# A graph network on one core: four gather buffers in the last stage, and a semaphore for each buffer of the first stores

## The chip, the core and the metric

The kernel runs on one core of a Trainium2 chip. Time is the device time of one execution in microseconds (us), lower is better. The core has five engines, each with its own instruction queue: PE (matrix products), DVE (vector work), ACT (activations), POOL (here it only issues indirect transfers) and SP (here it only issues plain transfers). They are ordered against each other by semaphores alone.

## The reference

Nodes carry rows of 128 numbers, and 12,500 edges, sorted by destination, carry a source, a destination and two types. Cut to what matters:

```python
h = relu(layernorm(x))
x = x + first_layer(h)     # per type (5): h[src] @ W, summed over equal destinations, divided by a count
h = relu(layernorm(x))
# twice: 16 types, each matrix a mix of 8 matrices; the messages are normed by a count
agg = segment_sum(norm * (x @ W[type])[src], dst)
x_  = leaky(layernorm(agg + x @ root + bias))      # x_ is the next layer's x
out = x + x_                                       # after the second of these layers
```

Every one of the 50,000 rows goes through both layers ("dense" work); only rows that are a destination of an edge get messages.

## The kernel before

The rows are worked in 100 dense tiles of 500 rows, the edges in NG = 25 groups of GE = 500 edges. A group has number i, buffer q = i % 2, and k = i // 2. The stages follow each other:

- **P**: for each group DVE finds where equal destinations run (`contb`) and which types hold (`hotb`); SP stores both to memory (`store_runs`, into `cont_dram` and `mask_dram`), to be loaded again later as rows that all partitions share (`load_edges`). Dense tiles run beside it. The order of one group on PE, ACT and DVE is written out by hand in `ORDER_P`; `C0` is the start of a group on DVE.
- **A**: POOL gathers the rows of sources and destinations from `x` into `gat`; the first layer and two tables (`tab1`, `tab2`) result. `ORDER_A` sets the order. POOL first stores and looks up node numbers (`node_row`, `found`), which needs nothing of the other engines' work in P.
- **B**: first half of the messages, out of `tab1`, beside the last dense tiles (`ORDER_B`).
- **C**: second half, out of `tab2` (`ORDER_C`): PE turns the gathered rows (`N0`, `turn_rows`), DVE scales them (`scaled`), PE multiplies by eight matrices (`M`), DVE sums along runs (`V0`), adds and norms (`U`), and adds the result to the row of `x` in `x1b` (`U9`); POOL scatters `x1b` to `out` (`O0`).

What sets the order around the change:

- `gat` is a tile of [125, 2, 8, 128]. In stages B and C only the first four of the eight rows of each q are used, so there are two buffers; in stage A the last four hold the destinations' rows.
- In stages B and C `gather_m` gathers group i + 3 at step `I0` of group i. It is four indirect transfers, and waits until PE has turned the group that had the buffer (`m_gT[q]`). PE turns group i + 2 in group i and waits for its gather (`g_s[q]`). On POOL a gather stands ahead of the scatter of the same step.
- `x1b` has two buffers. SP loads group i + 1 into it (`load_x1`) when the scatter of group i - 1 has landed (`st_out`).
- In stage P the first two groups' stores count on one semaphore, `st_first`; later ones on `st_runs[q]`. DVE reuses the buffer q at `C0`.

```python
done = st_first if type(i) is int and i < 2 else st_runs[q]      # SP, store_runs
elif i > 1:
    dve.wait_ge(st_first, 64)                                    # DVE, C0 of groups 2 and 3
reuse(pool, m_gT[q], k + (uses(q) if l else 0))                  # POOL, gather_m
pe.wait_ge(g_s[q], (k + 1 + (1 + l) * uses(q)) * 64)             # PE, N0
```

Loops: SP, DVE, ACT and PE run most groups in hardware loops, two groups in a pass (`each_group`) or four (`each_four`), with the first and last groups written out; POOL's program is written out for all groups.

Of the kernel before, what the change touches and what calls it, by code (L numbers as in the profile page):

```python
# [36 lines left out]
TG = 4  # L37
NT = E // P
NG = NT // TG
# [16 lines left out]
def gnn_kernel(nc, x, src, dst_ext, dst_both, et_both, et5, w0, b0, v1, comp1, root1, bias1, g1, be1,  # L56
               v2, comp2, root2, bias2, g2, be2, out):
    ctx = ExitStack()
    with ctx:
# [3 lines left out]
        def sem(name):  # L63
            return ctx.enter_context(nc.semaphore(name))
# [128 lines left out]
        coef_now, coef_turned, coef_ready = sem("coef_now"), sem("coef_turned"), sem("coef_ready")  # L193
        st_first = sem("st_first")
        st_runs = [sem("st_runs0"), sem("st_runs1")]
# [15 lines left out]
        g_s = [sem("g_s0"), sem("g_s1")]  # L211
        g_d = [sem("g_d0"), sem("g_d1")]
        ld_e = [sem("ld_e0"), sem("ld_e1")]
        ld_x1 = [sem("ld_x10"), sem("ld_x11")]
# [114 lines left out]
        def message_group(kind, i, k, q):  # L329

            return ahead2(i, k, q) if kind == "N" else ahead(i, k, q)

        def uses(q):

            return (NG + 1) // 2 if q == 0 else NG // 2
# [30 lines left out]
        def _(sp):  # L366
# [41 lines left out]
            def store_runs(i, q):  # L408
                done = st_first if type(i) is int and i < 2 else st_runs[q]
                sp.dma_start(cont_dram[:, bass.ds(i * GE, GE)], contb[0:1, q, :]).then_inc(done, 16)  # L410
                sp.dma_start(mask_dram[:, bass.ds(i * GE, GE)], hotb[64:64 + BLK, q, :]).then_inc(done, 16)
# [8 lines left out]
            def pass_p(i, k, q, four):  # L420
                if not is_last(i):
                    sp.wait_ge(dve_const, 1)
                    reuse(sp, cnt_hot, i)
                    load_count(i + 1, 1 - q)
                if type(i) is not int or i > 0:
                    if is_last(i):
                        sp.wait_ge(cnt_hot, i)
                    store_runs(i - 1, 1 - q)
                if type(i) is int and i == 3:
                    sp.wait_ge(st_first, 64)  # L430
                    load_edges(0, 0)
                    load_edges(1, 1)
                ((last, _, _),) = steps_p(i, k, q, four)
                store_out(last)
# [88 lines left out]
        def _(pool):  # L523
# [76 lines left out]

            def gather_m(tab, i, k, q, l):
                pool.wait_ge(slots_ready, 1)
                reuse(pool, m_gT[q], k + (uses(q) if l else 0))
                gather(i, q, 0, tab, sidx, g_s)
# [4 lines left out]
            pool.wait_ge(t_x1[1], uses(1))  # L609
            gather_m(tab1, 0, 0, 0, 0)  # L610
            gather_m(tab1, 1, 0, 1, 0)
            gather_m(tab1, 2, 1, 0, 0)

            def pass_b(i, k, q):
                for x_ in ORDER_B:
                    if x_[0] == "I" and ahead3(i, k, q):
                        gather_m(tab1, *ahead3(i, k, q), 0)

# [11 lines left out]

            gather_m(tab2, 0, 0, 0, 1)
            gather_m(tab2, 1, 0, 1, 1)
            gather_m(tab2, 2, 1, 0, 1)
            for par in range(2):
                pool.wait_ge(d_st[par], MOVED * (NI // 2))

            def pass_c(i, k, q):
                for x_ in ORDER_C:
                    if x_[0] == "I" and ahead3(i, k, q):
                        gather_m(tab2, *ahead3(i, k, q), 1)  # L640
                    elif x_[0] == "O":
                        scatter(i, k, q)
# [195 lines left out]
        def _(pe):  # L838
# [133 lines left out]

            def messages(x_, group, l):
                if group is None:
# [3 lines left out]
                if x_[0] == "N":  # L978
                    if j == 0:
                        pe.wait_ge(g_s[q], (k + 1 + (1 + l) * uses(q)) * 64)  # L980
                        reuse(pe, m_t if l else m_g, i)
                        turn_rows(turn_bank, gat[:, q, :, :]).then_inc(m_gT[q], 1)
                elif j < B1 + LEAD:
# [27 lines left out]
            def two_halves(order, l):  # L1011
                for x_ in stream("N", 3) + stream("M", B1 + LEAD):
                    messages(x_, (0, 0, 0), l)
                for x_ in stream("N", 3):
                    messages(x_, (1, 0, 1), l)

                def one(i, k, q, four=None):
                    for x_ in order:
                        if x_[0] in "XYZ":
                            dense(x_, steps_b(i, k, q, four))  # L1020
                        elif x_[0] in "MN":
                            messages(x_, message_group(x_[0], i, k, q), l)
                        elif x_[0] == "U":
                            edge_rows(x_, i, k, q, l)
                if l:
                    each_group(pe, one, 3)
                else:
                    each_four(pe, one, 2, 7)

# [9 lines left out]
        def _(dve):  # L1039
# [139 lines left out]
            def pass_p(i, k, q, four):  # L1179
                n = i + 1  # L1180
                for x_ in ORDER_P:
# [3 lines left out]
                    elif (kind, j) == ("C", 0):  # L1185
                        dve.wait_ge(ld_cnt[q], (k + 1) * 112)
                        if type(i) is not int or i > 3:
                            dve.wait_ge(st_runs[q], (k - 1) * 32)
                        elif i > 1:
                            dve.wait_ge(st_first, 64)  # L1190
                        v.tensor_tensor(contb[:, q, :], dstb[:, q, 1:GE + 1], dstb[:, q, 0:GE], ALU.is_equal)
# [222 lines left out]
```

## Time and profile before

| what | value |
|---|---|
| median of 3 runs | 1575.21 us (1570.63 to 1578.38) |
| the profiled execution | 1570.59 us, its span in the trace 1568.8 us |
| PE busy in the span | 1198.3 us (76%) |
| DVE busy | 1196.1 us (76%) |
| ACT busy | 949.0 us (60%) |
| POOL busy | 936.2 us (60%) |
| moved by transfers | 270.69 MB, 173 GB/s on average |

Shares over the whole span mix four stages with different limits, so the stages have to be read one by one. Times of day in the rows are us from the start of the span. A busy time of POOL counts the call that issues an indirect transfer, not the transfer itself; "idle before <-X" names what ended an engine's idle time, and "issue" means that nothing in the profile was waited for.

### The profile page before, as it was taken

The page shows a single profiled execution, that of the slowest core. Times are in us where ns is not written, and L with a number is a line of the kernel's source. Part 1 is how long each engine was busy: PE and PEld are TensorE (multiplying, and loading weights), DVE is VectorE, ACT ScalarE, POOL GpSimd, SP SyncE. Part 2 cuts the span into 40 slices and gives each one's busy share as a digit, 9 for nine tenths or more (in the row PEclk, how much of TensorE's full clock was granted, in tenths as well). Part 3 has the DMA queues.
Part 4 walks back from the last instruction along what each step waited for, and adds up shares of the span by engine and source line. Part 5 has one row for each costly group of instructions (what it writes and reads, how often), then busy time and mean ns, then how long its engine had stood idle before and what let it go on. Part 6 is the DMA issues. An engine that isn't in the chain of part 4 may idle for free.

```text
span 1568.8 us, 25887 instructions
## 1 busy us (share of the span) xinstructions
PE 1198.3 (76%) x5882; PEld 841.5 (54%) x5882; DVE 1196.1 (76%) x3160; ACT 949.0 (60%) x3701; POOL 936.2 (60%) x713
## 2 busy tenths in 40 slices
PE   2567677677776777777775899999996887888875
PEld 2556566466665666656654565666663343444432
DVE  5588788877778777787775799999996666777774
ACT  2566666588888888888885566666774121212221
POOL 6868678676666764444512644444431677888773
PEclk9688888788788887888787899999998888999997
DMA  4355454355655555555545788888887578788771
GB/s 120 60 111 100 93 99 100 72 145 141 152 141 138 147 145 145 144 136 148 142 126 156 222 265 273 255 274 261 272 270 237 157 219 227 234 235 234 231 231 42
DMA packets 243215, 270.69 MB, mean 173 GB/s; under 512 B 54002, under 2 KB 210666, under 8 KB 243164
## 3 DMA queue, kind: packets, MB, share of 16 engines
q10 hardware_dynamic: 65920, 127.25, 26.6%
q1 hardware_dynamic: 130844, 110.68, 26.6%
q0 software_dynamic: 46400, 32.22, 9.7%
q8 instruction: 16, 0.26, 0.1%
q14 instruction: 35, 0.29, 0.1%
HBM read 191.99 MB, written 77.97 MB: 172 GB/s over the span
## 4 chain that ended last, share of the span: by engine, by line
PE 23%; ACT 21%; DMA 15%; issue 14%; DVE 13%; POOL 9%; SPq 4%; ACTq 1%; DVEq 1%; POOLq 0%
PE bank L990 8%; ACT sq_d L664 7%; DMA xin<-in_x 7%; PE bank L868 5%; PE bank L852 5%; POOL gat L548 5%; POOL out L626 4%; DMA gat<-tab,sidx 4%; DMA mask_dram<-hotb 4%; PE bank L857 3%; ACT ne L673 2%; ACT fd L685 2%; ACT nd L673 2%; ACT sq_e L664 2%; ACT mv_d L657 2%
## 5 line engine op out<-in xcount | busy, mean ns | idle before, releaser
L548 POOL DMA_INDIRECT gat<-tab,sidx x200 | 293.9, 1469 | 285.9 <-PE bank L852 131.0
L990 PE MATMUL bank<-scaled,wt 128*128 128x500 f32 x800 | 396.0, 616 | 17.6 <-DVE scaled L1317 17.6
L852 PE MATMUL bank<-ident,nd 125*128 125x125 f32 x1200 | 228.4, 322 | 187.0 <-DVE nd L1114 168.1
L548 POOL DMA_INDIRECT gat<-in_x,gidx x200 | 251.6, 1258 | 198.2 <-DVE x1e L1276 129.8
L1317 DVE TENSOR_TENSOR scaled<-fe,coefb 128x1000 f32<-128x1000 f32 x200 | 236.9, 1195 | 86.2 <-PE bank L990 72.3
L852 PEld LDWEIGHTS bank<-ident,nd 125*128 125x128 f32 x1200 | 160.0, 165 | 248.8 <-DVE nd L1114 153.9
L664 ACT ACTIVATE sq_d<-bank 125x128 bf16<-125x128 f32 x800 | 208.9, 275 | 123.2 <-PE bank L868 113.3
L990 PEld LDWEIGHTS bank<-scaled,wt 128*128 128x128 f32 x800 | 144.5, 201 | 126.1 <-issue 79.2
L664 ACT ACTIVATE sq_e<-bank 125x128 bf16<-125x128 f32 x300 | 77.4, 268 | 184.3 <-PE bank L857 180.0
L685 ACT ACTIVATE fd<-bank,ln 128x500 f32<-128x500 f32 x200 | 152.4, 762 | 54.3 <-PE bank L852 53.7
L1119 DVE SCALAR_TENSOR_TENSOR zd<-fd 128x500 f32<-128x500 f32 x200 | 134.9, 675 | 55.2 <-ACT fd L685 55.1
L664 ACT ACTIVATION_READ_ACCUMULATOR sq_d<-bank 125x1 f32 x800 | 164.8, 206 | 0.0
L673 ACT ACTIVATE nd<-xin,mv_d 125x128 f32<-125x128 f32 x400 | 163.8, 483 | 1.5 <-DVE mv_d L1109 1.5
L626 POOL DMA_INDIRECT out<-x1b,tidx x100 | 126.8, 1268 | 59.9 <-DVE x1b L1348 31.4
L567 POOL DMA_INDIRECT node_row<-tidx x100 | 133.2, 1332 | 43.8 <-issue 43.8
L575 POOL DMA_INDIRECT found<-node_row,gidx x100 | 128.0, 1280 | 38.7 <-issue 34.8
L1114 DVE TENSOR_TENSOR nd<-bank,mv_d 125x512 f32<-125x512 f32 x200 | 138.4, 692 | 6.9
L685 ACT ACTIVATE te<-bank,ln 128x500 f32<-128x500 f32 x75 | 55.0, 764 | 136.8 <-PE bank L852 136.8
L868 PEld LDWEIGHTS bank<-wt,zd 128*125 128x125 f32 x800 | 133.8, 235 | 5.5
L868 PE MATMUL bank<-wt,zd 128*125 128x128 f32 x800 | 131.0, 318 | 0.0
L1103 DVE RECIPROCAL mv_d<-mv_d 125x4 f32<-125x4 f32 x300 | 51.5, 172 | 98.4 <-ACT mv_d L657 98.1
L868 PEld LDWEIGHTS bank<-wt,fd 128*125 128x125 f32 x800 | 116.6, 208 | 10.8 <-issue 6.5
(136 smaller groups left out, 2076.5 us busy)
## 6 DMA issues: line engine op xcount, KB each, us to landing
coefb<-coef_dram ACTq DMA_DIRECT2D x50, 2000.0 KB, 12.2
xin<-in_x ACTq DMA_DIRECT2D x96, 250.0 KB
out<-outr SPq DMA_DIRECT2D x100, 224.0 KB
own_dram<-fo SPq DMA_DIRECT2D x50, 250.0 KB, 7.4
own<-own_dram SPq DMA_DIRECT2D x50, 250.0 KB
tab<-ne SPq DMA_DIRECT2D x50, 224.0 KB
tab<-ye SPq DMA_DIRECT2D x50, 224.0 KB
x_dram<-x1e SPq DMA_DIRECT2D x25, 224.0 KB
```

Of the source, the lines that this page charges most:

```text
L548: pool.indirect_dma_start(out=gat[:, q, j0 + j, :], out_offset=None, in_=tab, in_offset=bass.IndirectOffsetOnAxis(ap=idx[:, i, j:j + 1], a ...
L567: pool.indirect_dma_start(out=node_row, out_offset=bass.IndirectOffsetOnAxis(ap=tidx[:, i, j:j + 1], axis=0), in_=tidx[:, i, TG + j:TG + j ...
L626: pool.indirect_dma_start(out=out, out_offset=bass.IndirectOffsetOnAxis(ap=tidx[:, i, j:j + 1], axis=0), in_=x1b[:, q, j, :], in_offset=No ...
L664: t = nc.scalar.activation(sq[:, j, :], b[0:P, j * D:(j + 1) * D], ACT.Square, accum_out=mv[:, j, SUM:SUM + 1])
L673: t = nc.scalar.activation(dst[:, j, :], rows[:, j, :], ACT.Identity, bias=mv[:, j, SHIFT:SHIFT + 1], scale=mv[:, j, INV:INV + 1])
L685: nc.scalar.activation(dst, src_, ACT.Identity, bias=ln[:, 2 * l + 1:2 * l + 2], scale=ln[:, 2 * l:2 * l + 1]).then_inc(done, 1)
L852: t = nc.tensor.transpose(b[:, j * P:(j + 1) * P], rows[:, j, :], ident[0:P, 0:P])
L868: t = nc.tensor.matmul(o, cols[:, e], wt[:, l, 0, :], start=False, stop=last and more is None)
L990: nc.tensor.matmul(msg_bank[q][:, 0:GE], wt[:, l, 1 + b, :], scaled[:, b % NS, :], start=(b == 0), stop=(b == B1 - 1)).then_inc(m_mm, 1)
L1114: v.tensor_tensor(dst[:, :, :], rows4(b), mv[:, :, INV:INV + 1].to_broadcast([P, TG, D]), ALU.mult).then_inc(done, 1)
L1119: v.scalar_tensor_tensor(dst, t_, SLOPE, t_, ALU.mult, ALU.max).then_inc(done, 1)
L1317: v.tensor_tensor(scaled[:, b % NS:b % NS + PAIR, :], fe[:, q, :].unsqueeze(1).to_broadcast([128, PAIR, GE]), coefb[:, q, b:b + PAIR, :], ...
```

## The change

In stage C `gat` is used as four buffers: group g has the half `g % 4 // 2` of row q = g % 2 (`gathered`). POOL gathers groups 0 to 3 at once, without a wait for stage C's own turns, and then group i + 4 at step `I0` of group i (`gather_last`). Each buffer has its own semaphore (`g_m`), and PE waits on that. Since a buffer's number is i % 4, PE runs stage C with `each_four` (2 groups first, 4 passes of four, 7 at the end), as it does stage B, where it ran `each_group` with 2 first, 10 passes of two and 3 at the end. In stage P `st_first` becomes a pair, one for each q, and each wait asks for its own buffer's stores.

```diff
-        st_first = sem("st_first")
+        st_first = [sem("st_first0"), sem("st_first1")]
+        g_m = [sem(f"g_m{b}") for b in range(4)]
+        def gathered(b):
+            return gat[:, b % 2, b // 2 * TG:b // 2 * TG + TG, :]
             def store_runs(i, q):
-                done = st_first if type(i) is int and i < 2 else st_runs[q]
+                done = (st_first if type(i) is int and i < 2 else st_runs)[q]
                 if type(i) is int and i == 3:
-                    sp.wait_ge(st_first, 64)
-                    load_edges(0, 0)
-                    load_edges(1, 1)
+                    for half in range(2):
+                        sp.wait_ge(st_first[half], 32)
+                        load_edges(half, half)
...
-            def gather_m(tab, i, k, q, l):
+            def gather_m(tab, i, k, q):
                 pool.wait_ge(slots_ready, 1)
-                reuse(pool, m_gT[q], k + (uses(q) if l else 0))
+                reuse(pool, m_gT[q], k)
                 gather(i, q, 0, tab, sidx, g_s)
...
-            gather_m(tab2, 0, 0, 0, 1)
-            gather_m(tab2, 1, 0, 1, 1)
-            gather_m(tab2, 2, 1, 0, 1)
+            def gather_last(g):
+                q = g % 2
+                pool.wait_ge(m_gT[q], uses(q) + (g // 2 - 1 if g > 3 else 0))
+                for j in range(TG):
+                    pool.indirect_dma_start(
+                        out=gathered(g % 4)[:, j, :], out_offset=None, in_=tab2,
+                        in_offset=bass.IndirectOffsetOnAxis(ap=sidx[:, g, j:j + 1], axis=0),
+                    ).then_inc(g_m[g % 4], 16)
+            for g in range(4):
+                gather_last(g)
             for par in range(2):
                 pool.wait_ge(d_st[par], MOVED * (NI // 2))
             def pass_c(i, k, q):
                 for x_ in ORDER_C:
-                    if x_[0] == "I" and ahead3(i, k, q):
-                        gather_m(tab2, *ahead3(i, k, q), 1)
+                    if x_[0] == "I" and i + 4 < NG:
+                        gather_last(i + 4)
                     elif x_[0] == "O":
                         scatter(i, k, q)
...
                     if j == 0:
-                        pe.wait_ge(g_s[q], (k + 1 + (1 + l) * uses(q)) * 64)
+                        if l:
+                            f, c = four
+                            f, b = (f + 1, c - 4) if c > 3 else (f, c)
+                            pe.wait_ge(g_m[b], (f + 1) * 64)
+                        else:
+                            b = q
+                            pe.wait_ge(g_s[q], (k + 1 + uses(q)) * 64)
                         reuse(pe, m_t if l else m_g, i)
-                        turn_rows(turn_bank, gat[:, q, :, :]).then_inc(m_gT[q], 1)
+                        turn_rows(turn_bank, gathered(b)).then_inc(m_gT[q], 1)
...
-                if l:
-                    each_group(pe, one, 3)
-                else:
-                    each_four(pe, one, 2, 7)
+                each_four(pe, one, 2, 7)
...
-                            dve.wait_ge(st_first, 64)
+                            dve.wait_ge(st_first[q], 32)
```

How the instructions stand on the engines is shown at three places; line numbers of the changed kernel are some 10 to 18 higher. First DVE in stage P, at the start of group 2, before and after.

```order
L1209 COPY cnt_all<-bank3 125x88 [waits cnt_summed]
L1146 TENSOR_TENSOR outr<-xin,bank2 125x512 [waits d_back]
L1191 TENSOR_TENSOR contb<-dstb 128x500 [waits st_first,ld_cnt0]
L1192 TENSOR_SCALAR hotb<-et5b,relno 128x500
L275 ISA [waits d_x0]
```

```order
L1224 COPY cnt_all<-bank3 125x88 [waits cnt_summed]
L1161 TENSOR_TENSOR outr<-xin,bank2 125x512 [waits d_back]
L1206 TENSOR_TENSOR contb<-dstb 128x500 [waits st_first0,ld_cnt0]
L1207 TENSOR_SCALAR hotb<-et5b,relno 128x500
L276 ISA [waits d_x0]
```

Nothing moved there; the wait names the semaphore of its own buffer. Next POOL at the start of stage C, before and after; the rows left out are the three further calls of each gather.

```order
L548 DMA gat<-tab2,sidx 125x128 [waits slots_ready,m_gT0,st_zn,st_zs]
...
L548 DMA gat<-tab2,sidx 125x128 [waits m_gT1,slots_ready]
...
L548 DMA gat<-tab2,sidx 125x128 [waits m_gT0,slots_ready]
...
L548 DMA gat<-tab2,sidx 125x128 [waits slots_ready,m_gT1,d_st1,d_st0]
...
L626 DMA out<-x1b,tidx 50000x128 [waits m_out]
```

```order
L639 DMA gat<-tab2,sidx 125x128 [waits m_gT0,st_zn,st_zs]
...
L639 DMA gat<-tab2,sidx 125x128 [waits m_gT1]
...
L639 DMA gat<-tab2,sidx 125x128 [waits m_gT0]
...
L639 DMA gat<-tab2,sidx 125x128 [waits m_gT1]
...
L639 DMA gat<-tab2,sidx 125x128 [waits m_gT0,d_st1,d_st0]
...
L630 DMA out<-x1b,tidx 50000x128 [waits m_out]
```

Five gathers now stand ahead of the first scatter instead of four, and the wait for the dense stores (`d_st`) stands at the fifth. From there on gathers and scatters alternate as before. Last PE in stage C, in the second group, around the turn of group 3, before and after.

```order
L857 MATMUL bank<-ident,msg 125x128 [waits m_out,m_sum]
L857 MATMUL bank<-ident,msg 125x128 x3
L990 MATMUL bank<-scaled,wt 128x500 [waits m_sc]
L852 MATMUL bank<-ident,gat 128x125 [waits m_t,g_s1]
L852 MATMUL bank<-ident,gat 128x125 x3
```

```order
L869 MATMUL bank<-ident,msg 125x128 [waits m_out,m_sum]
L869 MATMUL bank<-ident,msg 125x128 x3
L1008 MATMUL bank<-scaled,wt 128x500 [waits m_sc]
L864 MATMUL bank<-ident,gat 128x125 [waits m_t,g_m3]
L864 MATMUL bank<-ident,gat 128x125 x3
```

The order of PE's work is the same; the turn waits on the semaphore of one of four buffers.

## Rows read from the trace of the kernel before

**Rows 1.** Busy us (and instructions) by engine, first scatter to last gather of C.
```profile
core 0: us, PE busy (x) PEld busy (x) DVE busy (x) ACT busy (x) POOL busy (x), PEclk, DMA share, GB/s
1242.18:1523.50 281.32, 235.13 (x724) 116.19 (x723) 202.99 (x257) 60.33 (x232) 223.23 (x168) 0.92 0.79 228
```

**Rows 2.** Groups by line, same stretch, POOL: count, busy us, mean ns, idle before.
```profile
L548 POOL DMA_INDIRECT gat<-tab,sidx x84 | 115.7, 1377 | 25.6 <-issue 25.6
L626 POOL DMA_INDIRECT out<-x1b,tidx x84 | 107.5, 1280 | 37.9 <-issue 24.6 <-DVE x1b L1348 13.3
```

**Rows 3.** Waits, same stretch: who for whom, us in total, times, longest.
```profile
PE bank L852 <- DMA gat<-tab,sidx: 37.1, 18, 4.4
...
POOL out L626 <- DVE x1b L1348: 13.3, 6, 5.7
```

**Rows 4.** Timeline of POOL in stage C: start, us, call [idle before].
```profile
1206.80 1.21 POOL L548 DMA_INDIRECT gat<-tab,sidx  x1 [48.84 <-DMA tab<-ye]
...
1230.31 1.21 POOL L548 DMA_INDIRECT gat<-tab,sidx  x1 [4.07 <-PE bank L852]
...
1242.18 1.22 POOL L626 DMA_INDIRECT out<-x1b,tidx  x1 [5.74 <-DVE x1b L1348]
...
1521.99 1.21 POOL L548 DMA_INDIRECT gat<-tab,sidx  x1 [0.30 <-issue]
...
1528.11 1.19 POOL L626 DMA_INDIRECT out<-x1b,tidx  x1 [0.30 <-issue]
```

**Rows 5.** The chain that ended last, two pieces: start, us, what.
```profile
59.32 5.08 DMA mask_dram<-hotb
...
1521.99 8.12 DMA gat<-tab,sidx
```

**Rows 6.** Timeline of DVE, the sums of the last three groups (22, 23, 24).
```profile
1536.27 0.69 DVE L1348 TENSOR_TENSOR x1b<-x1b,bank 125x512 f32<-125x512 f32 x1 [0.28 <-PE bank L857]
...
1546.33 0.69 DVE L1348 TENSOR_TENSOR x1b<-x1b,bank 125x512 f32<-125x512 f32 x1 [0.80 <-PE bank L857]
...
1557.28 0.69 DVE L1348 TENSOR_TENSOR x1b<-x1b,bank 125x512 f32<-125x512 f32 x1 [1.31 <-PE bank L857]
```

**Rows 7.** SP and x1b: SP's waits, a reload's issue, landings of its transfers.
```profile
SPq L503 <- DMA out<-x1b,tidx: 270.9, 23, 20.1
...
1531.78 0.32 SPq L503 DMA_DIRECT2D x1b<-x_dram  x1
...
DMA to landing us min/median/max: 2.9/4.5/6.9
```

**Rows 8.** Timeline of DVE in stage P, around group 2.
```profile
53.93 0.68 DVE L1146 TENSOR_TENSOR outr<-xin,bank 125x512 f32<-125x512 f32 x1
64.49 0.72 DVE L1191 TENSOR_TENSOR contb<-dstb 128x500 bf16<-128x500 int32 x1 [9.89 <-DMA mask_dram<-hotb]
...
74.89 0.67 DVE L1191 TENSOR_TENSOR contb<-dstb 128x500 bf16<-128x500 int32 x1
```

**Rows 9.** Timeline of SP in stage P, the mask stores of groups 0 and 1.
```profile
48.99 0.49 SPq L411 DMA_DIRECT2D mask_dram<-hotb  x1
...
59.32 0.30 SPq L411 DMA_DIRECT2D mask_dram<-hotb  x1
```

**Rows 10.** Timeline, start of stage A: group 2's gather on POOL, its reader on DVE.
```profile
305.50 1.21 POOL L548 DMA_INDIRECT gat<-in_x,gidx  x1 [0.30 <-issue]
...
310.04 1.21 POOL L548 DMA_INDIRECT gat<-in_x,gidx  x1 [0.30 <-issue]
...
328.10 0.86 DVE L1093 BATCH_NORM_STATS2 st_e<-gat 125x6 f32<-125x128 f32 x4
```

**Rows 11.** Timeline of POOL, two of its four "issue" gaps above 1 us.
```profile
105.14 1.20 POOL L567 DMA_INDIRECT node_row<-tidx  x1 [7.97 <-issue]
...
769.88 1.29 POOL L548 DMA_INDIRECT gat<-in_x,gidx  x1 [9.88 <-issue]
```

**Rows 12.** Busy us by engine in stage B (columns as in rows 1).
```profile
866.00:1197.00 331.00, 321.44 (x1538) 200.60 (x1539) 306.45 (x643) 222.95 (x891) 145.54 (x92) 0.99 0.84 260
```

More of the change, by code:

```diff
@@ L609, in _ @@
             pool.wait_ge(t_x1[1], uses(1))
-            gather_m(tab1, 0, 0, 0, 0)
-            gather_m(tab1, 1, 0, 1, 0)
-            gather_m(tab1, 2, 1, 0, 0)
+            gather_m(tab1, 0, 0, 0)
+            gather_m(tab1, 1, 0, 1)
+            gather_m(tab1, 2, 1, 0)
             def pass_b(i, k, q):
@@ L616, in pass_b @@
                     if x_[0] == "I" and ahead3(i, k, q):
-                        gather_m(tab1, *ahead3(i, k, q), 0)
+                        gather_m(tab1, *ahead3(i, k, q))
             every_group(pass_b)
@@ L971, in _, with messages @@
             each_group(pe, pass_a)
-            def messages(x_, group, l):
+            def messages(x_, group, l, four):
                 if group is None:
@@ L1012, in two_halves, with one @@
                 for x_ in stream("N", 3) + stream("M", B1 + LEAD):
-                    messages(x_, (0, 0, 0), l)
+                    messages(x_, (0, 0, 0), l, (0, 0))
                 for x_ in stream("N", 3):
-                    messages(x_, (1, 0, 1), l)
-                def one(i, k, q, four=None):
+                    messages(x_, (1, 0, 1), l, (0, 1))
+                def one(i, k, q, four):
                     for x_ in order:
@@ L1021, in one @@
                         elif x_[0] in "MN":
-                            messages(x_, message_group(x_[0], i, k, q), l)
+                            messages(x_, message_group(x_[0], i, k, q), l, (four[0], four[1] + 2))
                         elif x_[0] == "U":
                             edge_rows(x_, i, k, q, l)
-                if l:
-                    each_group(pe, one, 3)
-                else:
-                    each_four(pe, one, 2, 7)
+                each_four(pe, one, 2, 7)
             pe.wait_ge(coef_ready, NG)
```

## The prediction

> **What bounds the kernel now.** The kernel has four stages in time: P (run lengths and dense tiles, to about 293 us), A (edges and tables), B (first message half) and C (second message half, with the scatters, from 1206.80 to the end). I read the busy time by stretch first. From the first scatter to the last gather of stage C, 281.32 us, no engine is full: PE 235.13, DVE 202.99, POOL 223.23, and the 16 DMA engines 0.79 [rows 1]. POOL's figure is too small, though. Grouped by line, its 168 calls there (84 gathers, 84 scatters) average 1377 and 1280 ns, and in front of almost every one stands an "issue" gap, 25.6 us over 84 gathers and 24.6 us over the scatters: 0.30 us each, in which POOL waits for nobody [rows 2]. One group of four gathers and four scatters thus holds POOL for 4 x (1.377 + 0.305) + 4 x (1.280 + 0.30) = 6.7 + 6.3 = 13.0 us. POOL is the pace of stage C; its only real waits are those for DVE's sum x1b, 13.3 us in 6 waits [rows 3], of which 5.74 us lie before the first scatter [rows 4]. PE in turn waits 37.1 us for gathers in 18 waits [rows 3]. Where nothing is gathered any more, the sums x1b come at 1536.27, 1546.33 and 1557.28, so PE, DVE and ACT need 10.1 to 10.9 us a group [rows 6]: less than POOL's 13.0.
>
> In stage P the waits of DVE show one that stands apart. The previous sum for the output ends at 53.93 + 0.68 = 54.61, and the next group's first operation starts at 64.49 after 9.89 us for the store of mask rows; the group behind it starts at 74.89 without a wait [rows 8].
>
> **Part 1, one semaphore for each buffer of the first runs' stores.** The old wait asks group 2 for 64, the stores of groups 0 and 1 together, though it reuses the buffer of group 0 only. The mask store of group 0 is issued at 48.99, that of group 1 at 59.32 [rows 9], and the chain of waits gives the latter 5.08 us to land [rows 5]. With the same 5.08 us the store of group 0 has landed at 54.07, before 54.61: group 2 starts at 54.61 and saves 9.88 us. Group 3 then starts 74.89 - 64.49 = 10.4 us later, at 65.0, and wants the store of group 1, landed at 64.40. SP issues the same transfers in the same order; what it issues after the third group's output hangs on DVE and moves with it. Bounds: if the store of group 0 took the 8.12 us of the slowest landing among my rows [rows 5], it would land at 57.1 and 7.4 us would be left; more than 9.89 cannot be had.
>
> Does the rest of stage P and A follow? PE, ACT and DVE do, since each hangs on the others. POOL doesn't: it works through its node-row calls by itself and reaches the gather of group 2 at 305.50, whose fourth call starts at 310.04 [rows 10]. That doesn't move. DVE reads this gather at 328.10 [rows 10], and would then at 318.22. Even with a landing of 8.12 us [rows 5] the data are there at 318.16. So I take no loss here; the cover is thin, though, and without it the price is what POOL is late, at most those 9.9 us.
>
> **Part 2, four buffers and gathers four groups ahead.** Removed: at the start of stage C POOL waits 4.07 us for PE to turn group 1 out of its buffer, before the gather of group 3 [rows 4]. Now groups 0 to 3 go out at once, from 1206.80; the gather of group 3 starts at 1230.31 - 4.07 = 1226.24, ends 6.1 us later, as it did, and group 4 follows until 1239.1. The first scatter waits for x1b at 1242.18 as before, so 6.7 us of gathers are now hidden in what was idle time.
>
> Moved: the last gather (group 24) stands in front of the scatter of group 20, no longer of 21. Before, from 1242.18 to 1521.99 + 1.21 = 1523.20 [rows 4], 281.0 us, POOL did 21 gather groups and 21 scatter groups, and waited 13.3 - 5.74 = 7.6 us; so a pair is (281.0 - 7.6) / 21 = 13.02 us. After, it does 20 of each: 260.4 us if it never waits. That is 20.6 us less.
>
> Does it wait? The scatter of group i comes at 1242.2 + 13.0 i at the earliest; x1b at 10.9 us a group is always there before it. What can then hold the sums is no longer the gather alone but the buffer x1b, of which there are two: its reload for group i+2 waits until the scatter of group i has landed. SP waits 270.9 us in all on that already [rows 7]. From the end of one scatter group (1528.11 + 1.19 = 1529.30 [rows 4]) to the issue of the reload at 1531.78 are 2.5 us, the second issue some 0.6, the landing 2.9 to 6.9, median 4.5 [rows 7]: 6 to 10 us. POOL comes back to the scatter of group i+2 only after 6.7 + 6.3 + 6.7 = 19.7 us. So POOL goes on without waits, and PE, DVE and ACT idle behind the reload instead of behind the gather.
>
> After the last gather the same work is left as before: its landing (8.12 us from the last call, [rows 5]), then three groups at 10 to 11 us, the last scatter and its landing; 1568.8 - 1523.20 = 45.6 us. The sum for group 22 may come a little later, since its reload waits for the scatter of 20 to land: 6.3 + 8 us behind the last gather and 0.69 for the sum give 15.0, where it was 1536.27 + 0.69 - 1523.20 = 13.8 [rows 6]. So 0 to 1.3 us are lost, and I take 0.6. Stage C: 20.6 - 0.6 = 20.0 us less.
>
> Edits at nothing: the wait of POOL for the tables' index drops out, but the 0.30 us gap stands before calls with and without waits. The wait for the dense stores moves from the fourth to the fifth gather; it was over by 1230.31, and the fifth now starts at 1232.4. PE issues the same matmuls; only its waits name other semaphores, and it loops over four groups four times where it looped over two groups ten times. If its longer code had a price, the nearest rows are POOL's unexplained gaps of 7.97 and 9.88 us [rows 11]; in stage B PE runs such a loop already, and is busy 321.44 of 331.00 us [rows 12]. I take 0.
>
> **The sum.** 9.9 + 20.0 = 29.9 us. The profiled execution took 1570.59, which becomes 1540.7. The median of the runs shown is 4.6 above it; 1575.21 - 29.9 = 1545.3.
>
> **Rivals.** (a) Transfers set the pace of stage C, not POOL: the DMA engines are at 0.79 there, and the gathers land 8.12 us after their last call. Then a group keeps its 281.0 / 21 = 13.38 us, only the one pair saved at the start counts (13.4 us), and the gain is 13.4 + 9.9 = 23.3: 1552. Against it: POOL's calls follow each other at the fixed 0.30 us, whatever is in flight. The Trainium skill, page "DMA: Bandwidth & Descriptors", section "Issuing engines are not separate DMA queues", says that transfers of all issuing engines interleave on the same 16 DMA engines; by that rule an earlier gather merely shares them with the coefficient loads, and the time would be that of (a). The trace shows room, not a full queue, at that share.
>
> (b) The gain of stage P doesn't get through, because POOL's fixed time at 305.50 holds the first groups of stage A: 20.0 us remain, 1555.
>
> (c) Stage C gains nothing, because the reload of x1b gives back what the gather no longer takes: 9.9 us remain, 1565.
>
> (d) Slower: the reload becomes the ring that sets the pace. From the scatter of i to that of i+2 pass the reload R, the step from sum to scatter (1242.18 less the sum's end, about 1 us) and 6.3 us of calls, for two groups. This sets the pace from R = 2 x 13.0 - 7.3 = 18.7 us on; to eat 29.9 us in 20 groups it must reach 21.7. At R = 25 a group takes 16.2 us, 64 more in all, and the kernel ends at 1609. For it: SP's waits are all there already. Against it: R is 6 to 10.
>
> (e) The longer code on PE stalls: 13 copies of the group's body instead of 7, six more, at 7.97 to 9.88 us each 48 to 59 us, which gives 1593 to 1605. On the Trainium skill's page "Runtime: NRT & Kernel Launch", section "Instruction fetch mechanics", a taken branch out of the resident code forces a fetch before execution goes on, which is a mechanism for such a stall. PE's stretch in stage B doesn't show one.
>
> **How the numbers follow.** Forecast (1540 to 1550) 0.66; (a) 0.12; (b) 0.08; (c) 0.05; (d) 0.04; (e) 0.05. The range leaves out (c), (d) and (e), 14 in 100, and the edges of the forecast: its lower end is the forecast with runs at the level of the profiled execution (1540.7) less 3.7 for POOL calls nearer their 1.21 us; the upper end is (b) and 3 us. So 1537 to 1558. About 0.5% is what a measurement of this kernel can tell from no change. Faster by more: 0.66 + 0.12 + 0.08 + 0.05 = 0.91; within: 0.03, an (e) with fewer stalls; slower: 0.06, the rest of (d) and (e).
>
> **What would show it.** In the profile after: no wait of DVE for the mask store at group 2, and stages A and B some 10 us earlier throughout, with no new wait of DVE for the gather of group 2; in stage C POOL without a wait of more than 0.7 us between the first scatter and the last gather, that stretch at 260 us, the wait before the first scatter down to about 3 us, PE's wait for gathers smaller, and DVE waiting at x1b for its reload. After the last gather, 45 to 47 us to the end. I am wrong if the pair on POOL comes at 13.4 us or more, if stage A begins earlier but ends where it did, or if PE shows gaps that no semaphore explains.

## The result and the profile after

The changed kernel takes 1556.18 us, the median of 4 runs (1555.88 to 1561.68), beside 1576.8 for the kernel before in the same rounds: ratio 0.9883 (95% interval 0.9845 to 0.9921). On the 1575.21 us that the forecast started from this is 0.9883 x 1575.21 = 1556.8, so the change took 18.4 us off. A later set gave 0.9874 (0.9843 to 0.9904), 1556.96 us. The forecast was 1545.3, so 11.5 us of the 29.9 did not come. The profiled execution took 1556.09 us, its span 1554.3. Line numbers move: L1191 to L1206, L1348 to L1363, L626 to L630, L998 to L1016; the gather of stage C, L548, is now L639.

From the first scatter to the end of the last gather, by engine (columns as in [rows 1]), and then POOL's calls there, by line (as in [rows 2]):

```profile
1237.40:1504.82 267.42, 217.08 (x703) 104.83 (x702) 194.81 (x249) 58.80 (x229) 218.94 (x160) 0.92 0.80 233
```
```profile
L630 POOL DMA_INDIRECT out<-x1b,tidx x80 | 109.6, 1370 | 26.1 <-issue 23.2 <-DVE x1b L1363 3.0
L639 POOL DMA_INDIRECT gat<-tab,sidx x80 | 109.3, 1367 | 24.4 <-issue 24.1 <-DVE x1b L1363 0.3
```

The stretch has 160 calls where it had 168: one pair has gone. But a scatter call takes 1370 ns where it took 1280. A pair (four gather calls and four scatter calls, with their gaps) is 267.42 / 20 = 13.37 us, not the 13.02 of the forecast. And POOL does not wait: most of the 3.0 us for x1b lie before the first scatter, and behind it no gap is longer than 0.31 us. The waits of the other engines there, in us in all, times and longest, as in [rows 3]:

```profile
PE bank L1016 <- DMA own<-own_dram: 42.0, 8, 9.5
DVE x1b L1363 <- DMA x1b<-x_dram: 39.9, 13, 9.2
...
DVE scaled L1332 <- PE bank L1008: 10.5, 20, 1.5
```

PE's 37.1 us for gathers [rows 3] are gone; it waits for `own` (the rows of the group's own nodes, which SP loads) and DVE for the reload of `x1b` instead, as forecast for x1b. In the kernel before (1235 to 1515 us) the last of these lines read:

```profile
DVE scaled L1317 <- PE bank L990: 56.4, 21, 6.2
```

SP's wait for scatters is there as before (as in [rows 7], the whole span):

```profile
SPq L507 <- DMA out<-x1b,tidx: 259.7, 23, 20.4
```

POOL's timeline, the rows that answer to [rows 4]:

```profile
1201.78 1.21 POOL L639 DMA_INDIRECT gat<-tab,sidx  x1 [48.26 <-DMA tab<-ye]
...
1237.40 1.68 POOL L630 DMA_INDIRECT out<-x1b,tidx  x1 [2.06 <-DVE x1b L1363]
...
1503.61 1.21 POOL L639 DMA_INDIRECT gat<-tab,sidx  x1 [0.30 <-issue]
1505.12 1.86 POOL L630 DMA_INDIRECT out<-x1b,tidx  x1 [0.31 <-issue]
```

The wait before the first scatter fell from 5.74 to 2.06. From the end of the last gather, 1503.61 + 1.21 = 1504.82, to the end of the span are 49.5 us, where it was 45.6. The last two links of the chain that ended last (as in [rows 5]) say behind what:

```profile
1510.31 7.13 DMA out<-x1b,tidx
1519.11 2.96 DMA own<-own_dram
```

A scatter of group 20 lands, SP then issues the reload of `x1b`, and only behind it the load of the next `own`, for which PE waits. The sums of the last three groups, as in [rows 6], keep their 10 to 11 us:

```profile
1520.75 0.69 DVE L1363 TENSOR_TENSOR x1b<-x1b,bank 125x512 f32<-125x512 f32 x1 [1.80 <-DMA x1b<-x_dram]
1530.80 0.69 DVE L1363 TENSOR_TENSOR x1b<-x1b,bank 125x512 f32<-125x512 f32 x1 [0.79 <-PE bank L869]
1541.76 0.69 DVE L1363 TENSOR_TENSOR x1b<-x1b,bank 125x512 f32<-125x512 f32 x1 [1.31 <-PE bank L869]
```

Stage P, DVE (as in [rows 8]), and the first operation of DVE between P and A:

```profile
54.54 0.68 DVE L1206 TENSOR_TENSOR contb<-dstb 128x500 bf16<-128x500 int32 x1 [0.56 <-DMA mask_dram<-hotb]
...
64.54 0.67 DVE L1206 TENSOR_TENSOR contb<-dstb 128x500 bf16<-128x500 int32 x1
...
76.36 0.68 DVE L1206 TENSOR_TENSOR contb<-dstb 128x500 bf16<-128x500 int32 x1 [2.30 <-DMA mask_dram<-hotb]
...
287.95 0.36 DVE L1258 TENSOR_SCALAR rdeg<-cnt_all 125x400 f32<-125x400 f32 x1
```

The same operation in the kernel before:

```profile
295.46 0.36 DVE L1243 TENSOR_SCALAR rdeg<-cnt_all 125x400 f32<-125x400 f32 x1
```

SP's store for which group 4 waits, as in [rows 9], and group 2's gather and its reader in stage A, as in [rows 10]:

```profile
69.05 0.27 SPq L415 DMA_DIRECT2D mask_dram<-hotb  x1
```
```profile
305.75 1.21 POOL L552 DMA_INDIRECT gat<-in_x,gidx  x1 [0.30 <-issue]
```
```profile
320.56 0.86 DVE L1108 BATCH_NORM_STATS2 st_e<-gat 125x6 f32<-125x128 f32 x4
```

Group 2 starts 9.95 us sooner, group 3 10.35; group 4 waits 2.30 us, and 7.5 us are left at the end of P. In stage A POOL comes no sooner, and DVE reads the gather 7.5 us sooner without a wait. Put together for the two profiled executions: stage P 7.5 less, stages A and B 2.5 more, from the first gather of C to the first scatter 0.2 more, the pairs 281.0 - 267.4 = 13.6 less, the tail 3.9 more: 14.5 us, which is 1570.59 - 1556.09. (The profiled execution of before lies 4.6 us under the median shown ahead, that of after at its own.)

### Why a call takes longer

The kernel keeps its tiles in two on-chip memories, SBUF and PSUM; PE writes its products to PSUM here, and the rows call a piece of it `bank`. Two pieces of the trace after, POOL's calls and DVE's operations (start, us):

```profile
1305.90 1.86 POOL L630 DMA_INDIRECT out<-x1b,tidx  x1 [0.30 <-issue]
1308.07 1.21 POOL L630 DMA_INDIRECT out<-x1b,tidx  x1 [0.31 <-issue]
1309.59 2.02 POOL L630 DMA_INDIRECT out<-x1b,tidx  x1 [0.30 <-DVE x1b L1363]
```
```profile
1305.47 1.20 DVE L1332 TENSOR_TENSOR scaled<-fe,coefb 128x1000 f32<-128x1000 f32 x1 [0.29 <-PE bank L1008]
...
1309.35 1.19 DVE L1332 TENSOR_TENSOR scaled<-fe,coefb 128x1000 f32<-128x1000 f32 x1
```

The call at 1305.90 begins while `scaled` runs; `scaled` ends at 1306.67 and the call at 1307.76, 1.09 us later. The call at 1309.59 ends at 1311.61, 1.07 us after `scaled` (1310.54). The call between begins under no such operation and takes 1.21. So a call doesn't pay for its own work only: begun under `scaled`, it lasts until that ends and some 1.08 us more. All calls of the stretch, sorted by what DVE was in the middle of when they began (number, mean ns; "leaky" is the step from `te` to `fe` or `fo`, which also reads two inputs from SBUF):

```
                          under scaled   under leaky   under neither
before                    55, 1515       14, 1430      99, 1211
after                     59, 1633       10, 1259      91, 1209
e4 half the coefficients  63, 1618       10, 1355      87, 1212
e5 fe in PSUM             59, 1210       20, 1482      81, 1212
```

A call under neither takes 1.21 us in every kernel. This is a theory, T1: the operations of DVE with two inputs in SBUF hold up POOL's calls, so the length of a call hangs on where DVE stands when it begins ("the lock" below). The rival T2: the transfers pace the calls, which is rival (a) of the prediction; it had even named 13.38 us a pair. The Trainium skill, page "SBUF — State Buffer", section "Who interferes with whom", states T1's rule: DVE and GpSimd (POOL here) share a pair of ports, held as an exclusive lock; a DVE instruction with two SBUF inputs contends with a GpSimd instruction that reads SBUF, and one with at most one SBUF input, outside the two-port performance modes, does not. The calls under `scaled` agree (1633 against 1209 ns); that the thing that a call reads is its list of row numbers is my reading, which no run isolates.

### The profile page after: what moved, and what is told of

It reads as the page before. It is cut to its first block, busy times and chain, and to the rows that moved or that the text cites. A ratio compares the mean times of both kernels' runs of the same rounds, so it can differ in the third digit from the quotient of the medians.

```text
span 1554.3 us, 25814 instructions
## 1 busy us (share of the span) xinstructions
PE 1189.0 (76%) x5882; PEld 831.9 (54%) x5882; DVE 1194.5 (77%) x3160; ACT 949.2 (61%) x3701; POOL 946.5 (61%) x713
## 4 chain that ended last, share of the span: by engine, by line
PE 23%; ACT 21%; DMA 16%; issue 13%; DVE 12%; POOL 11%; SPq 4%; ACTq 1%; DVEq 0%; POOLq 0%
ACT sq_d L676 7%; PE bank L1008 7%; DMA xin<-in_x 7%; POOL out L630 6%; PE bank L880 5%; POOL gat L639 5%; PE bank L864 5%; DMA mask_dram<-hotb 4%; PE bank L869 3%; ACT ne L685 2%; ACT fd L697 2%; ACT nd L685 2%; DMA out<-x1b,tidx 2%; ACT sq_e L676 2%; ACT mv_d L669 2%
## 5 line engine op out<-in xcount | busy, mean ns | idle before, releaser
L1008 PE MATMUL bank<-scaled,wt 128*128 128x500 f32 x800 | 385.7, 602 | 15.0 <-DVE scaled L1332 15.0
L1008 PEld LDWEIGHTS bank<-scaled,wt 128*128 128x128 f32 x800 | 141.0, 196 | 124.6 <-issue 87.5
L697 ACT ACTIVATE fd<-bank,ln 128x500 f32<-128x500 f32 x200 | 152.4, 762 | 53.7 <-PE bank L864 52.2
L639 POOL DMA_INDIRECT gat<-tab,sidx x100 | 137.1, 1371 | 78.4 <-DMA tab<-ye 48.3
L630 POOL DMA_INDIRECT out<-x1b,tidx x100 | 135.4, 1354 | 44.6 <-issue 28.3
L571 POOL DMA_INDIRECT node_row<-tidx x100 | 136.8, 1368 | 42.0 <-issue 42.0
L874 PE MATMUL bank<-bias,onesb 96*125 96x512 bf16 x225 | 104.6, 465 | 23.9 <-DVE zd L1134 14.2
```

The lines of the kernel that those rows point to most:

```text
L571: pool.indirect_dma_start(out=node_row, out_offset=bass.IndirectOffsetOnAxis(ap=tidx[:, i, j:j + 1], axis=0), in_=tidx[:, i, TG + j:TG + j ...
L630: pool.indirect_dma_start(out=out, out_offset=bass.IndirectOffsetOnAxis(ap=tidx[:, i, j:j + 1], axis=0), in_=x1b[:, q, j, :], in_offset=No ...
L639: pool.indirect_dma_start(out=gathered(g % 4)[:, j, :], out_offset=None, in_=tab2, in_offset=bass.IndirectOffsetOnAxis(ap=sidx[:, g, j:j + ...
L697: nc.scalar.activation(dst, src_, ACT.Identity, bias=ln[:, 2 * l + 1:2 * l + 2], scale=ln[:, 2 * l:2 * l + 1]).then_inc(done, 1)
L1008: nc.tensor.matmul(msg_bank[q][:, 0:GE], wt[:, l, 1 + b, :], scaled[:, b % NS, :], start=(b == 0), stop=(b == B1 - 1)).then_inc(m_mm, 1)
```

## The experiments

A word on the texts on record: where they say "three gather buffers", read "two buffers, gathers three groups ahead". Times are medians; a gain or loss against before is the ratio's, on 1575.21 us. "Pair" is the stretch above over its pairs, "tail" from the last gather's end to the span's end.

### The two parts of the change apart (e1, e2)

e1 is before with only this (and SP's wait for each half in turn):

```diff
-        st_first = sem("st_first")
+        st_first = [sem("st_first0"), sem("st_first1")]
-        dve.wait_ge(st_first, 64)
+        dve.wait_ge(st_first[q], 32)
```


> Only the semaphore for each buffer of the first runs' stores; three gather buffers as before. Both theories on stage C (T1: DVE's operations with two SBUF inputs hold POOL's calls; T2: transfers pace them) expect the same here: the second wait of stage P for the mask store falls from 9.89 us to under 1, stage A starts 7 to 8 us sooner, stage C's pair of POOL calls stays at 13.4 us with 21 pairs behind its first scatter. Time 5 to 8 us under before, 1569 to 1572. If the lead is lost at the first gather of stage A (my rival b), within 2 us of before.

Measured: 1565.08 us, ratio 0.9962 (0.9946 to 0.9979), 6.0 us less; the wait of stage P is gone, stage A begins at 285.79 where it was 295.46, the pair 281.7 / 21 = 13.41 us. e2 is the rest of the change alone.

> Only the four gather buffers with gathers four ahead; the one semaphore for the first stores is kept, so stage P waits 9.89 us as before. By the trace of after: one pair of 13.4 us less behind the first scatter, 20 pairs of 13.3 to 13.4 us in place of 13.02, a tail 3 to 4 us longer: 1565 (1562 to 1568). By my forecast of 13.02 us a pair: 1557. If stage C gains nothing: 1575.

Measured: 1567.6 us, ratio 0.9956 (0.9933 to 0.9979), 6.9 us less; 20 pairs of 13.40 us, the tail 50.2. So stage C shows the same losses without the other part, and the two add up to 12.9 us, with intervals that reach the 18.4.

### TensorE's loop (e3)

```diff
-                if l:
-                    each_group(pe, one, 3)
-                else:
-                    each_four(pe, one, 2, 7)
+                each_four(pe, one, 2, 7)
```


> Before with TensorE's stage C loop written by four groups in place of two; three buffers as before, no other edit. If longer code costs TensorE its fetches (my rival e), 20 us or more above before; if not, within 3 us of before and the pair of POOL calls still 13.4 us.

Measured: 1577.29 us, ratio 1.0023 (1.0002 to 1.0044), 3.6 us more and at most 7. Rival (e), 20 us and more, falls. The pair is 285.5 / 21 = 13.60 us, above the 13.4 expected, and a price of a few us can't be ruled out.

### Transfers or the port: e4 and e5

```diff
-                act.dma_start(coefb[:, q, :, :],
-                              coefs_of(i, l * B1, B1).partition_broadcast(128)).then_inc(ld_coef[q], 16)
+                n = B1 // 2 if l else B1
+                act.dma_start(coefb[:, q, 0:n, :],
+                              coefs_of(i, l * B1, n).partition_broadcast(128)).then_inc(ld_coef[q], 16)
```


> After, but stage C loads 4 of a group's 8 rows of coefficients, each to all 128 partitions: 1 MB less of DMA traffic a group. The other 4 rows are left out and hold stage B's values; every instruction of DVE, PE and POOL stays. T2 (transfers pace POOL's calls): the pair falls from 13.37 us to 12.5 or less and the time to 1539 or less. T1 (DVE's operations with two SBUF inputs hold POOL): the pair stays at 13.2 to 13.5 us and the time at 1553 to 1559.

Measured: 1550.59 us, ratio 0.9865 (0.9841 to 0.9889). The stretch, and POOL's scatters in it:

```profile
1233.43:1502.80 269.37, 223.54 (x714) 108.77 (x714) 198.42 (x253) 60.34 (x231) 220.91 (x160) 0.92 0.60 154
```
```profile
L630 POOL DMA_INDIRECT out<-x1b,tidx x80 | 109.7, 1371 | 26.1 <-issue 23.2 <-DVE x1b L1364 3.0
```

The share of the DMA engines falls from 0.80 to 0.60 and the pair stays: 269.37 / 20 = 13.47 us, calls of 1371 ns. T2 falls. The time is 3 to 6 us under the changed kernel's (by ratio 2.8, within the two intervals; by medians 5.6) and below the 1553 of T1; in the trace most of that is the tail, which is 45.2.

```diff
+        fe_bank = [D1, D2]
+        def fe_of(q, l):
+            return fe_bank[q][:, 0:GE] if l else fe[:, q, :]
...
-                                        fe[:, q, :].unsqueeze(1).to_broadcast([128, PAIR, GE]),
+                                        fe_of(q, l).unsqueeze(1).to_broadcast([128, PAIR, GE]),
```


> After, with stage C's fe written to the two idle PSUM banks D1 and D2 in place of SBUF, so that DVE's product scaled has one SBUF input and one PSUM input; the same arithmetic, instructions, DMAs and waits. T1: POOL's calls that begin under scaled (59 of 160 in after, 1633 ns each against 1209 ns for calls that begin under no operation with two SBUF inputs) fall to 1.21 to 1.25 us, 1.2 us a pair: the pair 13.37 -> 12.1 to 12.4 us, 20 pairs 19 to 25 us less, time 1531 to 1541, if nothing else takes over as the bound. T2 (transfers, or the mere phase of the groups): the pair stays at 13.2 to 13.5 us and the time at 1553 to 1559.

Measured: 1534.46 us, ratio 0.9747 (0.9717 to 0.9777): 22 us under the changed kernel. Stretch, calls, and a piece of POOL and DVE:

```profile
1235.72:1483.40 247.68, 215.91 (x693) 103.58 (x693) 194.39 (x246) 58.82 (x229) 199.20 (x160) 0.94 0.86 251
```
```profile
L635 POOL DMA_INDIRECT out<-x1b,tidx x80 | 101.2, 1264 | 29.4 <-issue 23.8 <-DVE x1b L1368 5.6
L644 POOL DMA_INDIRECT gat<-tab,sidx x80 | 98.1, 1226 | 24.4 <-issue 24.1 <-PE bank L869 0.3
```
```profile
1243.29 1.22 POOL L644 DMA_INDIRECT gat<-tab,sidx  x1 [0.30 <-issue]
1244.81 1.39 POOL L644 DMA_INDIRECT gat<-tab,sidx  x1 [0.30 <-issue]
```
```profile
1242.47 1.20 DVE L1337 TENSOR_TENSOR scaled<-bank,coefb 128x1000 f32<-128x1000 f32 x1 [0.36 <-PE bank L1013]
...
1244.43 0.69 DVE L1139 SCALAR_TENSOR_TENSOR bank<-te 128x500 f32<-128x500 f32 x1
```

Same instructions, same length of `scaled` (1.20 us), more transfers in flight (0.86, 251 GB/s), and the pair is 247.68 / 20 = 12.38 us. The call at 1243.29 begins under `scaled`, now with one input in PSUM, and takes 1.22; the call at 1244.81 begins under the leaky step, which still reads SBUF twice, and is held to 1.39. T1 holds, and POOL was the pace.

### Without the lock, with the old gathers (e9, e12)

The edit of e5 on the kernel before:

> Before (three gather buffers, one semaphore for the first stores) with stage C's fe in PSUM, as in e5_fe_in_psum. T1: the calls under scaled (55 of 168 in before, 1515 ns each, 0.79 us a pair) fall to 1.21 us; the pair 13.38 -> 12.4 to 12.6 us unless the wait for TensorE behind the fourth gather (0.36 us a pair now) grows to fill the room; 21 pairs 261 to 265 us in place of 281, time 1554 to 1559. If that wait fills the room: 1565 to 1573, and the four buffers are then worth about 30 us once the lock is gone. With call lengths equal in both, the fourth buffer should bring what I had forecast for it: one pair less, 12.4 us, less 3 to 4 us in the tail, besides any such wait.

Measured: 1560.95 us, ratio 0.9908 (0.988 to 0.9937). POOL's calls, by line:

```profile
L553 POOL DMA_INDIRECT gat<-tab,sidx x84 | 103.4, 1231 | 25.6 <-issue 25.6
L631 POOL DMA_INDIRECT out<-x1b,tidx x84 | 101.1, 1204 | 53.7 <-DVE x1b L1353 31.5 <-issue 22.2
```

The calls are short again, but POOL now waits 31.5 us for the sums (6.1 of it before the first scatter), and the pair is 277.75 / 21 = 13.23 us. The trace alone accounts for less than the gain, so the same kernel ran again:

> The kernel of e9_before_fe_in_psum once more, since its profiled run was the slowest of its six (1566.6) and its stage C showed a pair of 13.2 us where its median was 13 us under before's. If the three-buffer ring bounds stage C once the lock is gone, the pair is 13.0 to 13.4 us again with 20 to 30 us of POOL's waits behind the first scatter, and the median's gain lies in the stages ahead or in the spread; if that trace was odd, the pair is 12.4 to 12.8 us and the waits are under 12 us. Time 1556 to 1566.

Measured: 1562.28 us, ratio 0.9924 (0.9887 to 0.9962); waits for x1b 19.8 us (6.1 before the first scatter), the pair 270.2 / 21 = 12.87: between the two outcomes expected. The two traces differ by 7.5 us in this stretch, and why isn't settled. Either way much of the room goes to a wait: with two gather buffers the sums come no faster, and PE waits 35.8 us for gathers in e9; with four (e5) POOL has no wait behind its first scatter. From here the change is worth nearly the 29.9 us of the forecast: e5 is 26.5 us under e9 and 27.8 under e12, stage P's part within it. In the traces of e12 and e5 the stretch gives 22.5 us (forecast 20.6) and stage P 9.4 (9.9), while the tail loses 6.4 (0.6). So the arithmetic on POOL holds once the calls have nearly one length in both kernels; that of the tail doesn't.

### The waits that the change left (e6, e7, e13)

e6 puts the stores ahead of the loads in SP's pass of stage P:

```diff
+                if type(i) is not int or i > 0:
+                    store_runs(i - 1, 1 - q)
                 if not is_last(i):
                     load_count(i + 1, 1 - q)
-                if type(i) is not int or i > 0:
-                    store_runs(i - 1, 1 - q)
```


> After, with stage P's SP program issuing the stores of the group before (continuation and mask rows) ahead of the seven loads of the next group's counts, in place of behind them. If the waits of DVE for the mask store that after still has in stage P (0.56, 2.30 and some of 0.3 to 1.0 us) come from the loads queued ahead of the store, they go and stage A begins 3 to 5 us sooner: 1550 to 1553. If the counts then land later than DVE wants them, no gain or up to 5 us more.

Measured: 1562.26 us, ratio 0.9914 (0.9886 to 0.9941), 5 to 6 us above the changed kernel. DVE's largest wait for a transfer in stage P (30 to 290 us), after and e6:

```profile
DVE contb L1206 <- DMA mask_dram<-hotb: 7.3, 8, 2.3
```
```profile
DVE contb L1204 <- DMA et5b<-in_et: 11.1, 12, 1.8
```

One wait took the place of the other. e7 deepens the ring of `x1b` (the buffers that it uses in turn), with the tile `xin`, which stage C leaves idle:

```diff
-                    reuse(sp, st_out[1 - q], 16 * TG * (k + q))
-                    load_x1(i + 1, 1 - q)
+                if i < NG - 3:
+                    reuse(sp, st_out[(i + 3) % 4], 16 * TG * ((i + 3) // 4))
+                    load_x1(i + 3, (i + 3) % 4)
```


> After, with x1b of stage C in four buffers (the idle xin) and its reloads three groups ahead, so that no reload waits for a scatter of the group two before. If the longer tail (49.5 us from the last gather to the end, 45.6 before) comes from the reload behind the last scatters and the load of own queued behind it, the tail falls to 44 to 46 us: 1551 to 1553, and the pair stays at 13.2 to 13.5 us by T1. If the reload ring also sets the pair's pace, 10 us or more below after.

Measured: 1555.84 us, ratio 0.9899 (0.9867 to 0.993); the pair 13.26, the tail 49.8. DVE's wait of 39.9 us for x1b is gone and bought nothing: DVE waits 42.4 us for PE's product of `own` instead. My expectation had mistaken the queue: SP still waits for the scatter of group i - 1 before it issues the next `own`. The end of e7's chain, and the waits of PE and DVE behind `own` (1237 to 1500 us):

```profile
1507.93 7.28 DMA out<-xin,tidx
1516.16 3.85 DMA own<-own_dram
```
```profile
PE bank L1017 <- DMA own<-own_dram: 42.4, 10, 8.9
DVE msg L1350 <- PE bank L1017: 42.4, 8, 9.3
```

e4 pointed to transfers as the cause of the tail, the chain to SP's queue. e13 tells these apart: e7 with reloads two groups ahead, so that SP waits for the scatter of group i - 2 only.

> After with four buffers of x1b, but the reload two groups ahead: before it issues the load of own for group i+2, SP now waits for the scatter of group i-2 to land, no longer for that of group i-1 as in after and in e7_x1_four_buffers. If the longer tail (49 to 53 us from the last gather's end in all traces with four gather buffers and the whole coefficients, 43 to 46 with three) comes from own queued on SP behind that scatter, the tail falls to 44 to 47 us, TensorE's waits for own go, and the time is 1550 to 1554; the pair stays at 13.2 to 13.5 us, as its length is DVE's and POOL's affair. If the tail comes from the share of transfers (it was 45.2 in e4_half_coefs), it stays at 49 to 53 us and the time at 1553 to 1559.

Measured: 1547.09 us, ratio 0.9837 (0.9812 to 0.9863), 3 us below the 1550 to 1554 expected. PE's waits between the first scatter and the last gather, complete:

```profile
PE bank L865 <- DMA gat<-tab,sidx: 30.1, 15, 3.7
PE bank L1009 <- DVE scaled L1333: 9.0, 22, 1.3
```

`own` is no longer among them, the tail is 43.8 us, and the pair 264.9 / 20 = 13.24: the transfers are as they were (0.82 of the DMA engines), so the tail's growth was SP's order. With SP's waits loosened the pair is hardly shorter, so rival (d) falls too. PE waits for gathers again, as POOL still sets the pace. Why e4 shortened it too is only argued: with lighter transfers the scatter and `own` land sooner.

### Several edits together (e8, e10, e14) and the change once more (e11)

> After with the three edits together: fe in PSUM, stores of stage P ahead of the loads, four buffers of x1b. T1: the gains add, 1556 less 19 to 25 (pairs), 3 to 5 (tail) and 3 to 5 (stage P): 1523 to 1532. T2: only tail and stage P, 1546 to 1551.

Measured: 1541.79 us, ratio 0.9797 (0.977 to 0.9825): e5, e6 and e7 in one, some 10 us above the 1523 to 1532 expected, and 7 above e5 alone, about what e6 costs.

> After with fe in PSUM and four buffers of x1b, without the edit of stage P that cost time in e6_stores_first. If the ring of x1b costs nothing once it is deep (tail unchanged in e7_x1_four_buffers), this is e5_fe_in_psum within 4 us: 1530 to 1538.

Measured: 1536.52 us, ratio 0.975 (0.9718 to 0.9782): as expected.

> The changed kernel as it is, beside the other runs on one chip. 1556 within 4 us; the pair 13.2 to 13.5 us and the tail 49 to 50 us again; the start of stage C 1197 to 1208 us after the span's start, as the spread of the other traces has it.

Measured: 1556.96 us; the pair 267.0 / 20 = 13.35, the tail 52.2, above what I expected.

> The same with fe in PSUM: 1534 to 1536 of e5 and e10 less the tail's 3 to 7 us if own is what lengthens it: 1528 to 1533. If not, 1532 to 1538. The pair 12.2 to 12.4 us either way.

Measured: 1529.59 us (1528.93 to 1531.84), ratio 0.9725 (0.9706 to 0.9744), faster than both kernels; the pair 245.1 / 20 = 12.25. Its tail is 48.0 though `own` isn't waited for. The last gather lands 8.99 us after its call, 0.9 later than before's 8.12 [rows 5]; the rest of the 2.4 us above before's tail stays open.

## Why the prediction was right and wrong

- **What bounds stage C: right.** POOL is the pace. Shorter calls shorten the kernel (e5), lighter transfers don't shorten the pair (e4). In the kernel before a second limit stood close behind: with short calls POOL waits for the sums there (e9, e12).
- **Part 1: right in its mechanism and nearly in size.** 9.95 us at group 2 against 9.88. At the end of P 7.5 are left in the trace after; by where stage A begins it is mostly 6 to 12, between 284.29 and 286.80 in e1, e4, e5, e7, e11, e13 and e14 (but 291.18 in e10, where DVE waits 10.7 us for mask stores) against 292.94 to 295.89 without this part, in before, e2, e3, e9 and e12. What I had not seen is that the stores of later groups can land late: that of group 2, issued at 69.05 on SP, releases DVE at 76.36, 7.3 us, where I took 5.08. In e1 no such wait is above 1.4. Rival (b) didn't happen.
- **Stages A and B.** I let the lead pass unchanged; after loses 2.5 us there. From `rdeg` to the first gather of C it is 911.3 us before and 913.8 after, and 910.8 to 916.7 over all sixteen traces, whose code is the same there, so this is no effect of the change that could be told.
- **The step that failed: "a pair is (281.0 - 7.6) / 21 = 13.02 us. After, it does 20 of each: 260.4 us if it never waits".** It never waited, and took 267.4. So 7.0 us are lost here; of the 15.4 us by which the two profiled executions fall short of 29.9, 3.3 are the tail's, 2.4 stage P's, 2.5 those of A and B and 0.2 lie before the first scatter. The prediction's own sign of being wrong, a pair of 13.4 us or more, came within 0.03 us of showing. I took the 1377 and 1280 ns as prices of the calls, but they are means over calls held up by DVE and calls that were not. A call under `scaled` went from 1515 to 1633 ns, and more of the calls began there. That is 4 x (1.367 + 1.370) - 4 x (1.377 + 1.280) = 0.32 us a pair, 6.4 in 20; gaps make up the rest of the 7.0. The saved pair itself came, at 13.4 us. That DVE's operations cost this is shown by e5. Why they fall differently against the calls stays open. DVE's wait for PE in front of `scaled`, 56.4 us before and 10.5 after, suggests that calls were free while it lasted; but in e13 it is back at 47.3 us and in e7 it is 8.7, and the time by which the calls of a pair exceed 1.21 us each is nearly the same in both, 1.17 and 1.19 us. Some of the 0.32 is spread: that time is 0.97 us a pair before but 1.08 and 1.11 in e1 and e3, and 1.29 after, with 1.27 to 1.32 in e2, e6 and e11.
- **The tail: sized wrong.** 0.6 us forecast, 0 to 1.3 as bounds; 3.9 measured. I followed x1b behind the landing of a scatter, but left out the reload's own issue and landing: the sum of group 22 ended 1520.75 + 0.69 - 1504.82 = 16.6 us behind the last gather, not 15.0, after a wait for that reload. And I had not seen the load of `own` queued behind x1b on SP. That this alone keeps the tail long is shown by e7 and e13 (49.8 and 43.8), one trace each; the 48.0 of e14 is not explained by it.
- **Rival (a)** gave 13.38 us a pair, the measured one to 0.01, for a reason that e4 disproves. Its sum of 1552 stands nearer to 1556 than mine, and shows that a matching number is no cause.
- **Rivals (c), (d), (e).** (c) is out, as the stretch gave 13.6 us. (d) is out by the time, by a POOL that never waited and by e13; (e) by e3, but for a few us.

The time lies in the range, near its upper end, by luck: I had opened it for (b), which did not happen.

## What to carry to other kernels

The mean length of an instruction is not its price where another engine can hold it: sort the calls by what the other engine is doing when they begin, and see whether the shortest class is the same in both kernels. A limit that hides behind another shows only when both are lifted: the lock alone gave 12 to 14 us, the fourth buffer with the stores 18, together 40. And when a wait is taken from an engine, read what stands behind the new waits in each queue, SP's too.

## What the hardware showed that I had not expected

An indirect DMA call on POOL, 1.21 us by itself, lasts to the end of DVE's running operation plus about 1.08 us when that operation has two inputs in SBUF (2.02 and 1.86 us in the rows above, up to 2.2), and is not touched by one with an input in PSUM (1.21 us, the mean of 59 calls under `scaled` in e5). DVE's operation isn't lengthened: `scaled` is 1.20 us in both.
